# Throwaway matmuls on TensorE ahead of the transposes, in the attention tiles and at the start of a two-layer audio tower

**Trace summary.** The page is one execution under the profiler, slowest core; times in us unless marked ns, Lnnn a source line. Parts: engine busy times, 40 slices in busy tenths (PEclk is TensorE's granted clock), DMA queues, the critical chain, the costliest instruction groups (busy, mean ns, idle before and its releaser), DMA issues.

```text
span 1115.9 us, 19252 instructions
## 1 busy us (share of the span) xinstructions
PE 909.9 (82%) x7162; PEld 564.2 (51%) x7167; DVE 532.1 (48%) x1027; ACT 320.0 (29%) x662; POOL 244.4 (22%) x181
## 2 busy tenths in 40 slices
PE   7978765679999999996766666797957749999995
PEld 4534454435665656664422222365545526666663
DVE  0782566452322223235789999336266542222224
ACT  3421111112232222221443334354111113333330
POOL 0004001111111121201077777214000112222220
PEclk9979856599999999999778888988966669999997
DMA  9314000000234244004500000000000115610103
GB/s 392 125 36 191 3 5 21 20 19 15 99 115 158 91 181 170 24 15 159 214 1 0 0 1 0 1 0 1 1 4 4 40 57 180 216 38 28 38 24 127
DMA packets 18270, 78.39 MB, mean 70 GB/s; under 512 B 2432, under 2 KB 9600, under 8 KB 12704
## 3 DMA queue, kind: packets, MB, share of 16 engines
q1 hardware_dynamic: 13792, 65.44, 15.7%
q0 software_dynamic: 4416, 12.06, 3.2%
HBM read 68.32 MB, written 9.18 MB: 69 GB/s over the span
## 4 chain that ended last, share of the span: by engine, by line
PE 50%; DVE 20%; issue 18%; POOL 5%; ACT 5%; DMA 1%; DVEq 0%; POOLq 0%; SPq 0%; ACTq 0%
PE ps L373 45%; DVE fm L1534 9%; POOL token_y L1060 2%; PE ps L557 2%; ACT fm L984 2%; POOL big L1047 2%; DVE fm L1540 2%; POOL rs L1037 1%; DVE rows L1135 1%; DVE h_rows L1375 1%; PE ps L381 1%; PE ps L632 1%; DVE stat L1115 1%; ACT fm L930 1%; DMA big<-x 1%
## 5 line engine op out<-in xcount | busy, mean ns | idle before, releaser
L373 PE MATMUL ps<-big 128*128 (+1 forms) x554 | 251.6, 604 | 5.0 <-ACT big L869 3.6
L373 PE MATMUL ps<-big,fm 128*128 x736 | 166.7, 379 | 1.4 <-ACT fm L888 0.8
L373 PEld LDWEIGHTS ps<-big 128*128 128x128 f32 x554 | 103.6, 194 | 121.3 <-issue 120.2
L373 PEld LDWEIGHTS ps<-big,fm 128*128 128x128 f32 x736 | 136.2, 190 | 18.5 <-issue 1.9
L1060 POOL DMA_INDIRECT token_y<-rows,dest x46 | 45.4, 987 | 353.9 <-DVE rows L1339 353.9
L373 PE MATMUL ps<-fm,tok_c 128*128 128x512 f32 x128 | 75.0, 718 | 53.4 <-DVE fm L1540 53.4
L1083 POOL TENSOR_TENSOR fm<-rows,big 128x1024 f32<-128x1024 f32 x32 | 102.1, 3209 | 60.4 <-DVE fm L1534 34.4
L1534 DVE TENSOR_TENSOR_SCAN fm<-fm 128x1024 f32<-128x1024 f32 x32 | 105.2, 3326 | 0.0
L1037 POOL TENSOR_TENSOR rs<-ve,neghalf 128x8 f32<-128x8 f32 x12 | 19.8, 1652 | 313.9 <-DVE ve L1127 313.9
L1327 DVE TENSOR_SCALAR big<-ps 128x512 f32<-128x512 f32 x46 | 31.8, 691 | 116.6 <-PE ps L373 116.6
L893 ACT ACTIVATE fm<-ps,eb_now 128x128 f32<-128x128 f32 x184 | 52.6, 369 | 114.7 <-PE ps L557 114.7
(11 more groups left out here) (220 smaller groups left out, 1140.9 us busy)
## 6 DMA issues: line engine op xcount, KB each, us to landing
big<-moe_gu SPq DMA_DIRECT2D x8, 2048.0 KB, 8.8
big<-moe_dn SPq DMA_DIRECT2D x16, 1024.0 KB, 5.1
big<-x SPq DMA_DIRECT2D x8, 1024.0 KB, 13.3
big<-moe_up SPq DMA_DIRECT2D x8, 1024.0 KB, 4.9
fm<-token_y SPq DMA_DIRECT2D x8, 512.0 KB, 5.6
l_c<-l_w SPq DMA_DIRECT2D x1, 3106.0 KB, 27.4
sorted_x<-rows SPq DMA_DIRECT2D x4, 512.0 KB, 2.9
ga_c<-ga_w SPq DMA_DIRECT2D x1, 1912.5 KB, 32.3
```

The costliest lines, as they stand in the source:

```text
L373: return nc.tensor.matmul(o, a, b, start=start, stop=stop_, **kw)
```

**Starting point.**

| | before |
|---|---|
| time, median of 3 runs | 1118.86 us (1117.36 to 1120.93) |
| profiled execution, own time | 1117.76 us |
| its span | 1115.9 us |
| mean granted TensorE clock over the span | 0.876 of full speed |
| PE busy | 909.9 us (82%), 7162 records |
| DVE busy | 532.1 us (48%) |
| ACT busy | 320.0 us (29%) |
| POOL busy | 244.4 us (22%) |

**Task.**

```python
h = _L0_tok_ref(x, q, Wk, Wv)                      # 64 clips, 125 frames -> 16 tokens each, attention pooling
h = h + _L0_attn_ref(_layernorm(h), ...)           # 16 heads, causal within a clip, relative bias, then a norm
h = h + _L0_ffn_ref(_layernorm(h), ...)            # 8 experts, top 2 of them, and one shared expert
h = h + _L1_attn_ref(_layernorm(h), ...)           # gated state-space layer with single-head attention
h = h + _L1_ffn_ref(_layernorm(h), ...)            # 16-head causal attention, then 8 experts, top 2 of them
```

```python
attn = jnp.einsum('bhqd,bhkd->bhqk', q, k) / jnp.sqrt(jnp.float32(d))
w = jax.nn.softmax(jnp.where(causal, -jnp.inf, attn) + bias, axis=-1)
o = jnp.einsum('bhqk,bhkd->bqhd', w, v).reshape(b, s, d)
y = x + o @ proj_w.T + proj_b
```

**Patch.** A function `keep_warm(bank, count)` issues `count` matmuls of a 128x128 block of ones with the first 512 columns of the constants, into a PSUM bank whose content nobody reads. It is called with four in front of the wait for `normed` in `turn_half`, with one in front of each tile's scores (behind the wait for the scores' banks), and with two behind the first small products, ahead of the wait for the first frames. Nothing waits for these matmuls and they signal nothing.

```diff
             def mm(o, a, b, start, stop_, **kw):
                 return nc.tensor.matmul(o, a, b, start=start, stop=stop_, **kw)
 
+            def keep_warm(bank, count):
+                for _ in range(count):
+                    mm(ps[:, bank, :], part(tok_c, TOK_PACK, "ones"), tok_c[:, 0:512], True, True)
+
             def turn_half(n, half):
 
                 src = xh if n == 0 else ya
+                keep_warm(2 * half, 4)
                 pe.wait_ge(normed, n * T + HT * (half + 1))
                 for k in range(KD):
                     for i in range(HT):
...
                     if t >= 1:
                         pe.wait_ge(score_taken, b0 + t)
+                    keep_warm(0, 1)
                     for m in range(G):
                         for g in range(G):
                             for j in range(G):
...
             last.then_inc(qk_sum, 1)
+            keep_warm(0, 2)
             for i in range(T + 3):
                 if i < T:
                     pe.wait_ge(x_in[i], 16)
```

**After the run.** Slower: a run takes 1.8% more time than it did.

The kernel with the throwaways took 1139.91 us (median of 4 runs, 1131.16 to 1142.85) against 1118.18 us before (4 runs): ratio 1.0177, 95% interval 1.0116 to 1.0238. It is slower by 21.7 us.

What follows compares the result with a forecast made beforehand. The prediction took TensorE's in-order queue as the bound, throwaways being free only where it waits: 1118.9 us before, plus 3.5 for the turns, about 0 for attention and nothing for the start, gave 1122 us, range 1106 to 1138.

Steps and rivals of the forecast that it cites:

- The price of a throwaway: On TensorE, one throwaway is a float32 matmul of two records, costing about 0.67 us at the full clock, 1.33 at half.
- The turns: Throwaways in front of the transposes of both halves, at five places: together about +3.5 us.
- The first, second and fourth: First turn +1.6 us; turn after the output projection about -2 us; turn before the gated layer's exit +2.4 us.
- The turn after the first experts (n = 2): Transposes of halves behind the first experts: the throwaways there were to gain time, -0.5 us.
- the last turn: Transposes of halves at the last of the five places: the throwaways there were to cost +2 us.
- Attention: One throwaway per tile costs 0.7 to 1.3 us; output projection at full clock and gaps repay it: sixteen tiles, about 0.
- Slower: Whole kernel: the outcome of a longer time, chance 0.46, against 0.22 within 0.3% and 0.32 faster.
- The two throwaways at the start: At the kernel's start: both hide behind the loads, with no time added to the sum.

**Why the kernel became slower, and which steps of the prediction failed.**

The main cause: throwaway matmuls stand in an in-order queue, and TensorE had less idle time in front of the transposes than they take. With the turns' throwaways alone the kernel took 1133.62 us against 1117.61 (+16.0 us of the measured 21.7); with attention's alone 1123.58 us (+6.0 us). With every throwaway 32 columns wide and not 512 the kernel took 1126.15 us, so 13 of the 21.7 us go with their width. In each of the five turns (the places where a half's normalised rows are transposed, n = 0 to 4) four throwaways stand in front of either half. Four took 3.6 to 6.1 us; before, the queue had waited 3.1, 7.3, 0, 2.3 and 0.8 us in front of the second half. One set of four mostly fits, two do not: with the first halves' sets alone the kernel took 1116.24 us (no difference from before), with the second halves' alone 1121.40 us (+3.8), with both +16.0 us. Place by place it is less even: in the traces a single set cost up to 3.2 us (n = 2, second half; n = 4, first half).

- **The price of a throwaway was too low.** The prediction took 0.67 us at the full clock, from six records of 512 columns in two microseconds, and 1.33 us at half clock, from three. A window also counts records that begin before it or end behind it. In the timeline after, four throwaways at the full clock keep the transposes behind them back by 3.43 us (88.33 to 91.76 us): 0.86 us each, 28% more. At the half clock the kernel with the second halves' throwaways loaded the weights of 512-column records 0.855 us apart, 1.71 us for a matmul. The Trainium skill agrees with the measured price: FP8 and Floating Point Precision (TensorE Precision Notes) has float32 go through the array in four passes, and TensorE: Matmul & The Clock Gate (Back-to-back issue gap) gives N / 2.4 + 2.5 ns as the isolated gap of one matmul of N columns; taken for each of the four passes that is an estimate of 4 x (512 / 2.4 + 2.5) = 863 ns. By the 131 ns that the same section has for a sustained stream of 512 columns it would be an estimate of 524 ns, and that the trace does not bear out.
- **The turns were to cost 3.5 us and cost 16.0.** The prediction had +1.6, -2, -0.5, +2.4 and +2 (n = 0 to 4); the traces before and after show +2.9, -1.1, +4.4, +3.8 and +6.2, together 16.2. The first, second and fourth had the right sign. The turn after the first experts (n = 2) was to gain 0.5 us, which its waits do not allow: TensorE had waited 8.40 us in front of the first half and not at all in front of the second. After its first four throwaways TensorE idled another 4.97 us, the clock stood at 0.50 again, the transposes took 1.97 us as before, and the second four met no wait and took 4.81 us. In the last turn, for which the prediction names no row, the queue had waited only 0.81 us in front of the second half; 4.49 + 5.38 us of throwaways went into it, and the transposes and logits at the full clock returned 2.6 us (1.97 to 1.04, 3.55 to 1.92).
- **Attention was to come out at 0 and lost 6.0 us.** The prediction let a full clock in the output projection and the gaps inside a tile pay for one throwaway per tile of 0.7 to 1.3 us. In the trace after, a throwaway there took about 1.5 us in the mean. The clock rose in the mean (0.56 to 0.75 and 0.60 to 0.71), but while the throwaway itself and the small 32x32 products ran: of sixteen output projections fifteen took 1.66 us or more and one 1.03 us, where before it was fourteen and two. So that return was nothing; the shorter small products and the gaps gave back 13 of the 24 us that the sixteen throwaways take in this trace (18, if the median loss of 6.0 us is set against the same 24). That the rest is the throwaway's time and not its instructions: with attention's throwaway 32 columns wide the kernel took 1119.62 us, +2.1 us.
- **What held.** Slower was the likeliest of the three outcomes in the prediction, for the reason that it gave (the queue is in order, and a throwaway is free only where the queue waits anyway). Its time, 1122 us, was 18 us short, some 12 of them in the turns and 6 in attention, and 1139.91 us lies above the upper end of its range, 1138. The two throwaways at the start did not simply hide behind the loads: the first frames' transposes begin at 10.27 us instead of 7.67. But nothing of it is left at the last pooled tile, whose statistics start 1.1 us earlier than before.

What stays open: with all throwaways 32 columns wide the kernel took 1126.15 us, 6.4 us more than attention's narrow ones explain. The narrow sets in front of the halves took up to 1.75 us each, but in that kernel's trace, the shortest of its four executions (1122.34 us), the five turns together are only 1.7 us longer than before. Where the rest lies was not found. Nor does any run show why the first halves' throwaways alone cost nothing in the median when their turns lose 2.4 us in the trace.

**What to carry to other kernels.**

Filler work is work that is issued only to keep an engine busy. Price it like real work: in the queue's order, against the wait at that very place, and count a wait once, since what fills the first of two waits in a chain pushes the work into the second. Take the price from start to start in the timeline, not from the number of records in a short window. And ask whether the clock that the filler holds up is still up when the real work begins and whether that work is long enough to pay: here eight transposes returned 0.9 us and the four throwaways in front of them took 3.6 us or more.

**What the runs showed of the hardware that was not expected.**

Work far from the change moved too. At the end of the state-space scan, where no throwaway stands, eight records took 3.70 us before and 5.40 us in the kernel with the second halves' throwaways:

```profile
701.13 3.70 PE L373 MATMUL ps<-fm,tok_c 128*128 128x512 f32 x8 [3.45 <-DVE fm L1540]
```

```profile
702.20 5.40 PE L373 MATMUL ps<-fm,tok_c 128*128 128x512 f32 x8 [3.44 <-DVE fm L1546]
```

The granted clock from 700 to 730 us was 1.00 before and 0.83 in that kernel, with the same program there and nearly the same wait ahead of the records. Against the kernel before, the stretch from the turn behind the first experts to the gated attention, which holds the scan and no throwaway, came out between 2.5 us shorter and 2.8 us longer in the traces of the seven changed kernels. Whether earlier work or the single execution sets the moment at which the clock falls was not separated; kernels that differ by so little need many runs.

In the two attentions before, TensorE was busy 32 of 50 us and 42 of 64 us, most of its records being 32x32 matmuls, at a granted clock of 0.56 and 0.60; from 279 to 502 us, in the first experts, it was 1.00. And about every 3.6 us of the first attention one 16 KB packet of instructions is fetched (12 packets in 43 us). The Trainium skill, Runtime: NRT & Kernel Launch (Instruction fetch mechanics), says that a block is 256 instructions and that crossing into the next is "mostly hidden"; the seven gaps of 1.1 to 2.2 us in those 43 us, which nothing in the profile explains, each begin within 1.6 us of the start of such a packet, and five packets have no gap. That the one causes the other was not tried.
